# Six sequences loaded as 32 by 32 squares and turned by VectorE, in place of TensorE's transpositions

## What was changed

For sequences 2 to 7 the load itself puts the 32 by 32 squares of x in their transposed places: for each block of 128 channels four DMAs, each for 32 channels, put the sequence's rows in squares with row index within the square on partitions; every contiguous piece is 32 floats, 128 bytes. VectorE then transposes each square in place of TensorE (`xturn`, one instruction of 128x512 for each block, in beats 2 to 5), from one block's place to the one before it, with a new tile `turned` for the first. ScalarE and VectorE split from there in beats 7 to 10. Sequences 0 and 1 keep TensorE's transpositions; those of sequence 1 are spread over beats 9 and 10. The residual of the last sequence is loaded by rows once more, as `xstage` holds it no longer.

```diff
+BY_SQUARES = range(2, NSEQ)
+SQUARE = 32
...
-    if n == 1 and beat == 9:
-        steps += [("xt", 1, tb) for tb in range(TB)]
-    if beat in (9, 10) and n > 1 and n % 2 == 1 and n + 1 < HALVES:
+    if beat in (9, 10) and n % 2 == 1 and n + 1 < HALVES and (n + 1) // 2 not in BY_SQUARES:
         steps += [("xt", (n + 1) // 2, 2 * (beat - 9) + b) for b in range(2)]
...
+    following = (n + 1) // 2
+    if n % 2 == 1 and following in BY_SQUARES:
+        if beat in (2, 3, 4, 5):
+            steps += [("xturn", following, beat - 2)]
+        if beat in (7, 8, 9, 10):
+            steps += [("xsplit", following, beat - 7)]
...
+        turned = sb("turned", [P, L], F32)
...
+        def turned_block(kb):
+            return xstage[:, kb - 1, :] if kb else turned[:, :]
...
             def load_x(s, tb):
-                if s:
+                if s - 1 in BY_SQUARES:
+                    sp.wait_ge(x_lo_done, TB * by_squares(s - 1) + min(tb + 2, TB))
+                elif s:
                     sp.wait_ge(bank_ready, use["xt", s - 1, tb] + 1)
-                row = (s * TB + tb) * P
-                sp.dma_start(xstage[:, tb, :], x[row:row + P, :]).then_inc(x_in[tb], 16)
+                if s in BY_SQUARES:
+                    for a in range(P // SQUARE):
+                        at0 = tb * P + a * SQUARE
+                        src = x[s * L:(s + 1) * L, at0:at0 + SQUARE].rearrange("(b j) i -> j b i", j=SQUARE)
+                        dst = xstage[a * SQUARE:(a + 1) * SQUARE, tb, :].rearrange("j (b i) -> j b i", i=SQUARE)
+                        sp.dma_start(dst, src).then_inc(x_in[tb], 16)
+                else:
+                    row = (s * TB + tb) * P
+                    sp.dma_start(xstage[:, tb, :], x[row:row + P, :]).then_inc(x_in[tb], 16)
...
+                    if m >= HALVES - 2:
+                        sp.wait_ge(x_lo_done, TB * by_squares(NSEQ))
+                        sp.dma_start(xstage[:, tb, :], x[row:row + P, :]).then_inc(x_in[tb], 16)
+                        continue
...
+                    if s in BY_SQUARES:
+                        act.wait_ge(x_turned, TB * by_squares(s) + tb + 1)
+                        act.wait_ge(bank_ready, use["ip", 2 * s - 1, 1, X0] + 1)
+                        A(xT_hi[:, tb, :], turned_block(tb), ACT.Copy).then_inc(x_hi_done, 1)
...
+                elif kind == "xturn":
+                    s, kb = at
+                    dve.wait_ge(x_in[kb], 16 * x_blocks(s + 1))
...
+                    Vv.transpose(turned_block(kb), xstage[:, kb, :]).then_inc(x_turned, 1)
...
+                    if s in BY_SQUARES:
+                        TT(xT_lo[:, tb, :], turned_block(tb), f32(xT_hi[:, tb, :]), ALU.subtract).then_inc(x_lo_done, 1)
+                        continue
```

More of the change, by code:

```diff
@@ L292, in build @@
         temp_added = sem("temp_added")
-        x_hi_done = sem("x_hi_done")
+        x_hi_done, x_lo_done, x_turned = sem("x_hi_done"), sem("x_lo_done"), sem("x_turned")
         tap2_done, tap1_done, v1_done = sem("tap2_done"), sem("tap1_done"), sem("v1_done")
@@ L392, in z_of, with by_squares, x_blocks @@
             return zb_hi[:, i % 2, :, :], zb_lo[:, i % 2, :, :]
+        def by_squares(s):
+            return min(max(s - BY_SQUARES[0], 0), len(BY_SQUARES))
+        def x_blocks(s):
+            return TB * by_squares(s) + s - by_squares(s)
+        def turned_block(kb):
+            return xstage[:, kb - 1, :] if kb else turned[:, :]
         def by_dma(m):
@@ L506, in _ @@
                     sp.dma_start(out[row:row + P, :], row_tile(m, b)).then_inc(stored[tb], 16)
-                elif kind == "resload" and at[0] < HALVES - 2:
+                elif kind == "resload":
                     m, b = at
                     tb = pair_block(m, b)
+                    row = (m // 2 * TB + tb) * P
+                    if m >= HALVES - 2:
+                        sp.wait_ge(x_lo_done, TB * by_squares(NSEQ))
+                        sp.dma_start(xstage[:, tb, :], x[row:row + P, :]).then_inc(x_in[tb], 16)
+                        continue
                     if m >= 2:
@@ L513, in _ @@
                         sp.wait_ge(stage_used, NFLOAT)
-                    row = (m // 2 * TB + tb) * P
                     sp.dma_start(x2[:, tb, :], x[row:row + P, :]).then_inc(res_in[tb], 16)
@@ L554, in _ @@
                     s, tb = at
[L555 to L558, removed]
+                    if s in BY_SQUARES:
+                        act.wait_ge(x_turned, TB * by_squares(s) + tb + 1)
+                        act.wait_ge(bank_ready, use["ip", 2 * s - 1, 1, X0] + 1)
+                        A(xT_hi[:, tb, :], turned_block(tb), ACT.Copy).then_inc(x_hi_done, 1)
+                    else:
+                        k = use["xt", s, tb]
+                        act.wait_ge(bank_ready, k + 1)
+                        src = bank_of(k).rearrange("p (c t) -> p c t", c=CB)
+                        A(xT_hi[:, :, rows(tb)], src, ACT.Copy).then_inc(x_hi_done, 1)
                 elif kind == "conv":
@@ L649, in _ @@
                     n, c = at
-                    pool.wait_ge(*read_of(use["ip", n, c, X1]))
+                    for which in (V, X1):
+                        pool.wait_ge(*read_of(use["ip", n, c, which]))
                     G.tensor_tensor(cv[:, c, :], cv[:, c, :], cx1[:, :], ALU.mult).then_inc(v1_done, 1)
@@ L675, in _ @@
                     if m >= HALVES - 2:
-                        pool.wait_ge(bank_ready, use["xt", NSEQ - 1, tb] + 1)
+                        pool.wait_ge(x_in[tb], 16 * x_blocks(NSEQ) + 16)
                     else:
@@ L726, in _ @@
                     TS(arg, arg, PI_BELOW, -PI_BELOW, ALU.min, ALU.max).then_inc(net_step, 1)
+                elif kind == "xturn":
+                    s, kb = at
+                    dve.wait_ge(x_in[kb], 16 * x_blocks(s + 1))
+                    done = TB * by_squares(s) + kb
+                    if kb:
+                        dve.wait_ge(x_turned, done)
+                    elif s > BY_SQUARES[0]:
+                        dve.wait_ge(x_lo_done, done - TB + 1)
+                    Vv.transpose(turned_block(kb), xstage[:, kb, :]).then_inc(x_turned, 1)
                 elif kind == "kmm":
@@ L737, in _ @@
                     s, tb = at
+                    dve.wait_ge(x_hi_done, TB * s + tb + 1)
+                    if s in BY_SQUARES:
+                        TT(xT_lo[:, tb, :], turned_block(tb), f32(xT_hi[:, tb, :]), ALU.subtract).then_inc(x_lo_done, 1)
+                        continue
                     k = use["xt", s, tb]
-                    dve.wait_ge(x_hi_done, TB * s + tb + 1)
                     src = bank_of(k).rearrange("p (c t) -> p c t", c=CB)
@@ L928, in _ @@
                     if n % 2 == 0 and (c, t) == (0, V):
-                        pe.wait_ge(*read_of(use["xt", n // 2, TB - 1]))
+                        if n // 2 in BY_SQUARES:
+                            pe.wait_ge(x_lo_done, TB * by_squares(n // 2) + TB)
+                        else:
+                            pe.wait_ge(*read_of(use["xt", n // 2, TB - 1]))
                     at0 = COLS[t] * D + (2 * (n % 2) + c) * P
@@ L937, in _ @@
                     dst = free_bank(k)
-                    pe.wait_ge(x_in[tb], 16 * (s + 1))
+                    pe.wait_ge(x_in[tb], 16 * x_blocks(s + 1))
                     if s == 0 and tb == 0:
```

## The program it belongs to

```python
u  = x @ in_proj_w.T + in_proj_b               # 512 -> 1536
uc = conv3(u.T) + short_b                      # three taps along the sequence, per channel
x0, x1, v = split(uc, 3)
v  = fftconv(v * x1, k, filter_bias)           # causal, length 512; k from a small sine network
x  = layernorm(x + (v * x0).T @ out_proj_w.T + out_proj_b)
gate = silu(x @ Wg.T); up = x @ Wu.T           # quantized weights, 512 -> 1408
x  = layernorm(x + (gate * up) @ Wd.T)
```

## The kernel as it stood

| what | value |
|---|---|
| median of three runs | 1034.75 us (1033.9 to 1034.86) |
| the profiled execution, its span | 1034.23 us, 1032.4 us |
| TensorE matmul (PE) busy | 1004.5 us, 97% of the span |
| VectorE (DVE) busy | 723.4 us, 70% |
| ScalarE (ACT) busy | 426.9 us, 41% |
| GpSimd (POOL) busy | 566.4 us, 55% |
| granted TensorE clock, mean | 0.993 |
| DMA packets | 78075, of which 32672 under 512 B |

### One profiled run, no edit

One profiled execution on the slowest core, in us unless ns is written; L12 is line 12 of the kernel. 1 busy time (PEld: TensorE's weight loads), 2 busy tenths in 40 slices (PEclk: granted clock), 3 DMA queues, 4 the chain that ended last, 5 costly groups with the idle time before them and its releaser, 6 DMA issues.

```text
span 1032.4 us, 17632 instructions
## 1 busy us (share of the span) xinstructions
PE 1004.5 (97%) x6310; PEld 816.4 (79%) x6310; DVE 723.4 (70%) x1314; ACT 426.9 (41%) x929; POOL 566.4 (55%) x628
## 2 busy tenths in 40 slices
PE   8989799999999999999999999999999999999996
PEld 5578688888888888888888888888888888888774
DVE  5677666776777777767777766776777777685544
ACT  4765434334344333533443343434334344333242
POOL 4578654664646466374646547464653746475210
PEclk9999899999999999999999999999999999999999
DMA  8665111322232322423123232323223221322332
GB/s 250 205 194 174 62 54 55 102 85 76 82 101 78 84 61 85 116 82 80 59 78 103 82 82 83 83 74 101 62 83 75 90 72 45 99 73 82 92 105 70
DMA packets 78075, 95.98 MB, mean 93 GB/s; under 512 B 32672, under 2 KB 37408, under 8 KB 77988
## 3 DMA queue, kind: packets, MB, share of 16 engines
q1 hardware_dynamic: 77490, 94.77, 31.7%
q10 hardware_dynamic: 498, 0.08, 0.0%
HBM read 77.26 MB, written 11.27 MB: 86 GB/s over the span
## 4 chain that ended last, share of the span: by engine, by line
PE 85%; DVE 5%; issue 4%; ACT 3%; POOL 2%; ACTq 0%; DMA 0%; POOLq 0%; DVEq 0%
PE gate_up L1016 13%; PE gate_up L1017 13%; PE bank L870 11%; PE bank L871 10%; PE bank L872 10%; PE down L1027 7%; PE down L1028 7%; PE bank L976 5%; PE spectrum L871 1%; PE spectrum L870 1%; PE spectrum L872 1%; PE bank L942 1%; PE bank L951 1%; POOL acc L665 1%; POOL acc L658 1%
## 5 line engine op out<-in xcount | busy, mean ns | idle before, releaser
L664 POOL TENSOR_TENSOR acc<-acc,tmp 128x256 f32<-128x256 f32 x160 | 123.7, 773 | 152.2 <-DVE tmp L777 140.9
L629 ACT ACTIVATE hid<-gate_up,gate_scale 128x256 f32<-128x256 f32 x176 | 83.1, 472 | 220.5 <-PE gate_up L1017 219.6
L777 DVE TENSOR_TENSOR tmp<-spectrum,filt 128x512 f32<-128x512 f32 x256 | 173.1, 681 | 1.2 <-POOL x L685 1.2
L1016 PE MATMUL gate_up<-x2T_hi,wg_sb 128*128 128x256 f16 x704 | 165.0, 275 | 0.0
L1017 PE MATMUL gate_up<-x2T_lo,wg_sb 128*128 128x256 f16 x704 | 163.3, 273 | 0.0
L1017 PE MATMUL gate_up<-x2T_lo,wu_sb 128*128 128x256 f16 x704 | 163.3, 273 | 0.0
L1016 PE MATMUL gate_up<-x2T_hi,wu_sb 128*128 128x256 f16 x704 | 163.3, 273 | 0.0
L658 POOL TENSOR_TENSOR acc<-acc,tmp 128x512 f32<-128x512 f32 x96 | 126.3, 1316 | 54.7 <-DVE tmp L777 54.0
L1027 PE MATMUL down<-wd_sb,hid_hi 128*128 128x512 f32 x352 | 149.1, 423 | 3.2 <-DVE hid_lo L860 2.0
L870 PE MATMUL bank<-xT_hi,win_hi 128*128 128x512 f32 x360 | 148.9, 414 | 1.6 <-POOL win_lo L647 1.0
L854 DVE SCALAR_TENSOR_TENSOR hid<-gate_up,up_scale,hid 128x256 f32<-128x256 f32 x176 | 84.5, 480 | 84.1 <-ACT hid L629 83.0
(11 more groups left out here) (159 smaller groups left out, 1906.2 us busy)
## 6 DMA issues: line engine op xcount, KB each, us to landing
wd_sb<-wd_scratch SPq DMA_DIRECT2D x176, 256.0 KB, 2.7
xstage<-in_x SPq DMA_DIRECT2D x32, 256.0 KB, 4.1
x<-in_x SPq DMA_DIRECT2D x28, 256.0 KB, 2.8
out<-x SPq DMA_DIRECT2D x28, 256.0 KB, 3.3
x<-in_win SPq DMA_DIRECT2D x12, 256.0 KB, 4.7
acc<-in_decay SPq DMA_DIRECT2D x4, 256.0 KB
x<-in_wout SPq DMA_DIRECT2D x4, 256.0 KB, 2.8
x2T_hi<-in_wu SPq DMA_DIRECT2D x4, 256.0 KB, 3.8
```

What stands on the lines that cost most here:

```text
L664: G.tensor_tensor(acc[:, i, 0, :], acc[:, i, 0, :], t[:, 1, :], ALU.subtract)
L777: TT(dst, spectrum[j % 2][:, :, :], k_part, ALU.mult).then_inc(made_done, 1)
L1016: mm(dst, w[:, kb, rows(q)], x2T_hi[:, kb, ts], start=kb == 0, stop=False)
```

## Measured

Change in run time: -0.31%.

The kernel became slightly faster: 1031.95 us median of 8 runs (1029.64 to 1033.17) against 1034.8 us (1033.28 to 1038.52) before, a ratio of 0.9969 with a 95% interval of 0.9956 to 0.9982. That is 2.85 us, where I had forecast a loss of 11 us. The profiled execution took 1032.62 us, its span 1030.8 us.

The account below looks back on a forecast made before the run. It took TensorE, busy for 97% of the span, to bound the kernel: 1034.75 us, less 11 us for removed transpositions, plus 22 us for load bursts (20 us feed-forward, 2 us start), gave 1046 us, range 1022 to 1105 us.

Parts of the forecast that it names:

- TensorE's gain: TensorE's stream: each converted sequence drops sixteen transpositions, 1.7 us, and a weight-load bubble or two; six give 10 to 11 us.
- The stall of each burst: Feed-forward: a sequence's load, 16 us, outlasts the down-projection weights' 12 us of slack; five bursts stall TensorE 4 us each.
- The first load: Start of the kernel: the first burst meets the weight conversion and costs perhaps 2 us more.
- The strongest way to the other side: Down projection's weight queue: if a burst is through in under 12 us, nothing stalls and the time is 1024 us.
- VectorE's turns: VectorE: 24 turns of 128x512, some 16 us on an engine with 30% idle time; little expected to reach TensorE.

Follow-up runs that it names:

- Two other variants: The change plus 96 unused identity transpositions on TensorE, 1040.97 us (ratio 1.0059); and the change without VectorE's 24 turns, 1030.32 us (ratio 0.9953).

## Review

### Why the prediction was wrong, and in what it was right

**The main cause of the outcome.** The change takes 11 us out of TensorE's stream and pays about 6 us of them back at one place: the first load in squares, for sequence 2, stands in the middle of the weight conversions of the start. With that load alone moved behind the conversions, the kernel took 1025.81 us against 1031.95 us with the change and 1034.63 us before. With sequence 2 left to TensorE it took 1028.95 us, faster with five sequences converted than with six.

**TensorE's gain: right.** I had put 10 to 11 us to the removed transpositions. A sequence brings 1.84 us by the distances of the down projection's matmuls around them (3.67 and 3.57 us before, 2.70 and 2.70 us after), six bring 11 us, and with 96 transpositions run again for nothing the kernel took 9.0 us longer than the change.

**The stall of each burst: wrong, and this step decided the sign.** I had priced the load of a sequence at 16 us on the queue, between 8 us by issue alone and 35 us by the queue's mean packet, against 12 us that the down projection's weights can wait; five stalls of 4 us followed. The load takes 8.8 to 10.5 us in the five places of the feed-forward, 9.34 us in the one shown, close to the lower bound: sixteen issues 0.58 us apart, where the row loads stood 0.5 us apart. So the 20 us of stalls came to one wait of TensorE of 0.4 us. It was close, though: the weights behind the five loads landed 1.6, 0.9, 1.4, 0.1 and 2.4 us before their matmul started, so a burst could last 10 to 12 us, where I had put 12. By these margins, as an estimate, bursts 2 us longer would have stopped TensorE at four of the five places. The mean packet, 68 ns, was the wrong measure: it is a mean over many packets of 2 KB, which take a median of 84 ns in the records of the kernel before, while pieces of 128 bytes took 13 ns in the mean in those after. At 512 pieces an engine these are 6.7 us of work. The trace of the kernel before held a better bound than the one I used: packets of 256 bytes stood in its records with 18 ns in the median, which makes 9.2 us for 512.

The Trainium skill, "DMA: Bandwidth & Descriptors", section "Specifications", says that transfers need at least 512 bytes apiece to run at line rate. The trace agrees: 128 bytes in 13 ns are 9.8 bytes/ns, 2 KB in 84 ns are 24; but this kernel needs few bytes here, not the rate.

**The first load: named, and sized too small.** I had given it 2 us more, beside five bursts of 4 us. It was the dear one, and the five others cost TensorE 0.4 us by waits for weights. In the profiled execution it is 4.4 us at two waits of TensorE, one for a bank that the short convolution had not yet read, one for a sum that GpSimd makes behind the same step. By the run with the load moved it is 6.1 us; up to 1.6 us of that may be TensorE's clock, which stood at half speed (1.2 GHz) for a shorter time in that run. I can't assign that part. Over all runs the mean granted clock was 0.987 to 0.992 with the change and 0.991 to 0.996 with the load moved. Two other variants, which leave the load in its place, had the second slow stretch as short as that run (granted clock 0.91), and their first feed-forward matmul still came at 129.49 and 130.53 us, against 124.65 us with the load moved and 130.84 us with the change. The way was not the one that I had drawn. ScalarE, busy for only 41% of the span, was the link: it waited 5.94 us for quantized weights whose load was issued at 91.39 in place of 84.79, and held up the convolution step behind their conversion, on which both waits hang.

**The strongest way to the other side** was that the bursts clear in time and the kernel takes 1024 us. The condition held, if narrowly, and the time was missed by 8 us: about 6 for the start, and the rest for small waits that TensorE now runs into. With the start mended, 1025.81 us comes within 2 us of it.

**VectorE's turns: nearly right.** I had expected little of their 16 us to reach TensorE. They take 0.70 us each, and leaving them out brought 1.6 us, with intervals that overlap. The timelines put about 0.3 us to one beat in each of five rounds (beat 6 of the odd rounds 5 to 13), and these delays go when the turns go.

**What is left open.** In the profiled execution, from the first feed-forward matmul to the end, 7.1 us of the 11 us remained. Of the other 3.9 us, about 1.5 us are the delays that go with the turns, 0.4 us is the wait for weights, and 1.6 us are two waits of TensorE for the transposed input of the feed-forward, which the list of waits before has not. In both, a DMA that brings this input took longer than usual to land, 4.4 and 4.3 us against 2.5 us. The kernel before had landings as slow, up to 4.4 us, without such a wait, and with the 96 transpositions run again for nothing the wait is gone too: TensorE now reaches that input sooner. Why some landings are slow no run shows.

### What to carry to other kernels

Price a load of many small pieces by the smallest packets that the trace already has, and by the issues that it takes, not by the queue's mean packet; then compare it with the slack of whatever stands behind it in the same queue. Do that at each place where the load is issued: the same 9 us that cost 0.4 us of waiting beside a three-slot prefetch cost about 6 us in the start, where another engine's next input came right behind. Look at the margin of every occurrence, too: it was 2.4 us at the one shown and 0.1 us at another. When a repeated change brings less than its count says, look at its first occurrence before its mean.

### What I had not expected of the hardware

Four transfers of 256 KB in 2 KB rows held SyncE for 2.00 us, sixteen of 64 KB in pieces of 128 bytes for 9.34 us: 0.50 and 0.58 us for one, with 128 and 512 pieces in it. The price went with the number of transfers far more than with that of pieces. The Trainium skill, "DMA: Bandwidth & Descriptors", section "Anatomy of one DMA — SWDGE (gpsimd) path", says that many descriptors can be issued before their cost shows; it says this of GpSimd's path, and SyncE's issues here agree. VectorE's turn of 128x512 in fp32 took 0.70 us, as long as its subtraction of that shape, 0.68 us.
